# Decays within sub-blocks of 32 tokens, and factors between sub-blocks, in a linear-attention and MLP kernel

## What was changed

cU and Eb shrink from 454 to 268 columns. The exponents for k are kept only relative to the start of the key's own sub-block (128 columns), beside the 128 for r. Six further columns hold, for each feature, the decay between the starts of two sub-blocks. ktil gets four rows of 128 columns (512 in place of 320); the product for each key's own sub-block is written by one instruction to the diagonal (kdiag), and the parts for later sub-blocks i = 3, 2, 1 are made from the diagonal by multiplying with the i decays, each repeated over 32 tokens. The product for rtil comes between the two.

```diff
-KT_OFF = [0, 32, 96, 192]
 KT_SZ = [32, 64, 96, 128]
-R_C = 320
-DEL_C = 448
-EPS_C = 449
-ES_C = 450
-NE = 454
-EST = 456
+R_C = 128
+DEL_C = 256
+EPS_C = 257
+ES_C = 258
+G_C = [0, 262, 263, 265]
+NE = 268
+EST = 268
...
-        for s in range(KT_SZ[i]):
-            U[:, KT_OFF[i] + s] = ind[:, s] - ref
+        for j in range(i):
+            U[:, G_C[i] + j] = (ind[:, j * W - 1] if j else zero) - ref
+        for s in range(i * W, (i + 1) * W):
+            U[:, s] = ind[:, s] - ref
...
-    ktil = sb("ktil", [128, KSL, 320], BF16)
+    ktil = sb("ktil", [128, KSL, 512], BF16)
...
-                                   ktil[64 * u:64 * u + 64, sl, KT_OFF[i]:KT_OFF[i] + sr],
+                                   ktil[64 * u:64 * u + 64, sl, 128 * i:128 * i + sr],
...
-            ins = e.transpose(tbb[:, 128 * k:128 * (k + 1)], ktil[:, k, 192:320], idn[:, :])
+            ins = e.transpose(tbb[:, 128 * k:128 * (k + 1)], ktil[:, k, 384:512], idn[:, :])
...
+    def kdiag(a, b, n):
+        w = ktil[:, a:b, 0:160 * (n - 1)]
+        return bass.AP(w.tensor, w.offset, [w.ap[0], w.ap[1], [160, n], [1, 32]])
...
-        for i in range(NSUB):
-            e.tensor_mul(out=ktil[:, a:b, KT_OFF[i]:KT_OFF[i] + KT_SZ[i]],
-                         in0=kfm[p % 2][:, a:b, t0:t0 + KT_SZ[i]],
-                         in1=Ec[:, a:b, KT_OFF[i]:KT_OFF[i] + KT_SZ[i]]).then_inc(s_kt, 1)
+        e.tensor_mul(out=kdiag(a, b, 4),
+                     in0=kfm[p % 2][:, a:b, t0:t0 + 128].rearrange("q s (i t) -> q s i t", t=32),
+                     in1=Ec[:, a:b, 0:128].rearrange("q s (i t) -> q s i t", t=32)).then_inc(s_kt, 1)
         e.tensor_mul(out=rtil[:, a:b, :], in0=rfm[p % 2][:, a:b, t0:t0 + 128],
                      in1=Ec[:, a:b, R_C:R_C + 128]).then_inc(s_rt, 1)
+        e.wait_ge(s_kt, 8 * c + 4 * hh + 1)
+        for i in (3, 2, 1):
+            dst = ktil[:, a:b, 128 * i:128 * i + 32 * i]
+            e.tensor_tensor(out=dst.rearrange("q s (j t) -> q s j t", t=32), in0=kdiag(a, b, i),
+                            in1=Ec[:, a:b, G_C[i]:G_C[i] + i].unsqueeze(3).broadcast_to(
+                                [128, 4, i, 32]), op=ALU.mult).then_inc(s_kt, 1)
```

## What the kernel has to compute

```python
# attention with a decaying state, heads of 64, one step per token
xn = layernorm(layernorm(x))
w = sigmoid(xn @ Wx @ Ww + bw); k = xn @ Wk; v = xn @ Wv; r = sigmoid(xn @ Wr)
def step(state, inp):
    kt, vt, wt, rt = inp
    state = (1.0 - wt)[..., None] * state + kt[..., None] * vt[..., None, :]
    out = einsum('bhd,bhde->bhe', rt, state)
x = x + layernorm(outs @ Wo)
# then an MLP with int32 weights, scaled in groups of 128
h = layernorm(x) * gamma + beta
w1 = dequant(fc1_q, fc1_scales); w2 = dequant(fc2_q, fc2_scales)
x = x + layernorm(x + 0.5 * (silu(h @ w1 + fc1_bias) @ w2 + fc2_bias))
```

## The kernel as it stood

| | before |
|---|---|
| median of 3 runs | 939.44 us |
| the profiled execution, its own time | 940.37 us |
| its span (slowest core) | 938.8 us |
| TensorE matmul busy | 881.6 us (94%) |
| VectorE busy | 441.4 us (47%) |
| ScalarE busy | 375.4 us (40%) |
| GpSimd busy | 261.9 us (28%) |
| exponentials into Eb | 128 of 546 ns, 62.9 us |
| products into ktil | 32 each of 226, 285, 352 and 419 ns |

### Profiler output for the unedited kernel

One profiled execution on the slowest core, in us unless ns is written; L12 is line 12 of the kernel. 1 busy time (PEld: TensorE's weight loads), 2 busy tenths in 40 slices (PEclk: granted clock), 3 DMA queues, 4 the chain that ended last, 5 costly groups with the idle time before them and its releaser, 6 DMA issues.

```text
span 938.8 us, 18369 instructions; the slowest of 8 cores (934.0 to 938.8 us)
## 1 busy us (share of the span) xinstructions
PE 881.6 (94%) x6204; PEld 470.5 (50%) x6280; DVE 441.4 (47%) x866; ACT 375.4 (40%) x604; POOL 261.9 (28%) x303
## 2 busy tenths in 40 slices
PE   2898879999999999999889999999999999999995
PEld 1645446666666666666444444444444444444442
DVE  4211688888888888777774253200331004300123
ACT  2327544665746565747443401233013321043111
POOL 3435133333333333222220034310242003420041
PEclk9799889999999999999799999999999999999999
DMA  8999754455554545458969962130123101210011
GB/s 247 310 291 299 212 172 147 166 172 172 160 159 165 181 158 158 158 180 261 295 221 309 320 200 90 45 90 1 45 76 85 20 1 46 90 45 0 1 68 45
DMA packets 57559, 137.61 MB, mean 147 GB/s; under 512 B 21978, under 2 KB 22106, under 8 KB 56316
## 3 DMA queue, kind: packets, MB, share of 16 engines
q1 hardware_dynamic: 56972, 136.25, 46.2%
q0 software_dynamic: 64, 0.13, 0.1%
q10 hardware_dynamic: 432, 0.04, 0.0%
HBM read 102.98 MB, written 33.69 MB: 146 GB/s over the span
## 4 chain that ended last, share of the span: by engine, by line
PE 77%; DVE 10%; issue 6%; DMA 3%; ACT 3%; DVEq 0%; POOL 0%; SPq 0%; ACTq 0%; POOLq 0%
PE pb L778 23%; PE up L744 15%; PE op L744 8%; PE pb L611 7%; PE pb L596 7%; PE pb L582 6%; DVE xn_fm L845 3%; DMA wsa<-Wk 3%; PE up L623 2%; PE pb L528 1%; DVE ktil L875 1%; DVE bn L925 1%; DVE xr L920 1%; PE up L638 1%; PE tb L696 1%
## 5 line engine op out<-in xcount | busy, mean ns | idle before, releaser
L778 PE MATMUL pb<-fw,fh 128*128 128x512 bf16 x1004 | 220.6, 379 | 1.1
L778 PEld LDWEIGHTS pb<-fw,fh 128*128 128x128 bf16 x1024 | 100.2, 98 | 120.8
L744 PE MATMUL up<-fxn,fw 128*128 128x512 bf16 x647 | 149.3, 379 | 0.9
L1037 DVE SCALAR_TENSOR_TENSOR ft<-pb,ft 128x512 f32<-128x512 f32 x32 | 22.1, 691 | 236.3 <-PE pb L778 232.1
L744 PEld LDWEIGHTS up<-fxn,fw 128*128 128x128 bf16 x664 | 64.9, 98 | 78.1
L1193 ACT ACTIVATE fh<-up,b1col 128x512 bf16<-128x512 f32 x83 | 57.1, 688 | 102.2 <-PE up L744 102.2
L1209 ACT ACTIVATE fo<-ft,rs 128x1024 f32<-128x1024 f32 (+1 forms) x17 | 20.1, 1188 | 181.6 <-POOL rs L1320 181.6
L1135 ACT ACTIVATE Eb<-up 128x454 bf16<-128x454 f32 x128 | 62.9, 546 | 40.5 <-PE up L623 40.5
L744 PE MATMUL op<-fxn,fw 128*128 128x512 bf16 x325 | 77.2, 379 | 0.2
L1310 POOL TENSOR_SCALAR rs<-mv 128x1 f32<-128x1 f32 x16 | 3.8, 237 | 239.5 <-DVE mv L1047 239.4
L596 PE MATMUL pb<-wM,xn_fm 128*128 128x512 bf16 x241 | 59.2, 386 | 2.0 <-ACT wM L1072 1.2
(11 more groups left out here) (112 smaller groups left out, 1184.2 us busy)
## 6 DMA issues: line engine op xcount, KB each, us to landing
dqi<-q SPq DMA_DIRECT2D x58, 512.0 KB, 5.3
w_d<-dqw SPq DMA_DIRECT2D x48, 256.0 KB, 2.8
xr<-x SPq DMA_DIRECT2D x16, 512.0 KB, 5.4
u_d<-xr SPq DMA_DIRECT2D x16, 512.0 KB, 6.0
fw<-w_d SPq DMA_DIRECT2D x4, 2048.0 KB, 12.6
fu<-u_d SPq DMA_DIRECT2D x16, 512.0 KB, 4.4
out<-fo SPq DMA_DIRECT2D x15, 512.0 KB, 2.9
xb<-x SPq DMA_DIRECT2D x14, 512.0 KB, 3.5
```

The costliest lines, as they stand in the source:

```text
L744: ins = e.matmul(bank, fw1[:, c0:c0 + 128], fx[:, 512 * k:512 * (k + 1)], start=(k == 0), stop=(k == KSL - 1), skip_group_check=True)
L778: ins = e.matmul(pb[i % 4], fh[:, 512 * k + 128 * j:512 * k + 128 * (j + 1)], fw2[:, D * k + 512 * hf:D * k + 512 * (hf + 1)], start=(k == ...
L1037: e.scalar_tensor_tensor(out=tl, in0=pb[i % 4], scalar=0.5, op0=ALU.mult, in1=tl, op1=ALU.add).then_inc(s_t, 1)
```

## Measured

New time over old: 1.0184, so slower.

The changed kernel takes 956.85 us (median of 4 runs, 954.92 to 957.2) against 939.3 us for the kernel before in the same comparison: a ratio of 1.0184, 95% interval 1.0167 to 1.0202. It is slower by 17.5 us.

A forecast was written before the change was run, and what follows sets the result against it. One VectorE stretch sets the slot's pace: 0.82 us more, less 0.28 idle and 0.16 of matmuls, nets +0.38 a slot, 4.2 over eleven slots, about half that in the last ones: +5 us, 944.0 us, range 935 to 949.

The forecast's parts named there:

- 0.82 us a slot: VectorE, three later ktil products: reading one decay 32 times costs 0.41 us more a half, 0.82 us a slot.
- the rate: VectorE: a repeated decay runs at the one-element rate, some 1.04 ns an element against 0.5 where packed.
- the bound: In the 16 slots one VectorE stretch sets the pace, though TensorE is busy 98.50 of 100 us.
- 0.28 goes into idle time: VectorE's stretch has 0.28 us idle, before pev; so 0.82 us more work lengthens it by 0.54.
- 0.16 into shorter matmuls: TensorE: two exponent matmuls ahead of the projection lie outside VectorE's stretch; their shortening saves 0.16 us a slot.
- The other side: Repeated decay runs packed, VectorE's work unchanged: 0.4 us a slot saved, 933 us; chance of faster 0.2.

## Afterwards

### Why the prediction was wrong

- **The main cause of the loss.** Most of the 17.5 us, 14.7, comes from an order. Each slot works through a chunk of 128 tokens in two halves of 4 slices. The product rtil was moved ahead of the last three ktil products, so that rt0, a GpSimd product that reads rtil and Eb from SBUF and waits for rtil, starts while they run; the last of them is then held until rt0 ends. In the first half of each slot the three take 1.95 us, in the second, where rt0 comes later, 1.09. With rt0 made to wait for the last product, and nothing else edited, the kernel took 942.11 us in place of 956.85. In the kernel before, moving rtil ahead and taking the ktil products from the largest down took it from 939.6 to 948.8 us.
- **The account of the change.** Four times are on record: with the repeated decay 956.9 us, and 942.1 with rt0 made to wait; with a packed operand in its place (other factors, for timing alone) 944.2 and 931.7. So the rest of the change, the narrower exponent matmuls and exponentials above all, gives -7.6 us (931.7 against 939.3); the repeated decay +10.4 (942.1 against 931.7); the meeting with rt0 +14.7 (956.9 against 942.1). Taken in the other order the meeting is 12.4 and the repeated decay 12.7. The kernel before took 938.99 to 939.6 us in these comparisons, so each share is uncertain by some half a microsecond. Between the fourth and the fourteenth slot, where the distances repeat, the shares are the same in either order. The mean distance of the first halves was 25.12 us before (170.67 to 421.91), 24.69 with packed operand and late rt0 (164.43 to 411.30), 25.39 with the repeated decay and late rt0 (167.02 to 420.95), 25.54 with packed operand and early rt0 (166.80 to 422.22) and 26.24 after the change (169.72 to 432.16): -0.43, +0.70 and +0.85 us a slot.
- **What failed.** The prediction summed for VectorE "0.82 us a slot", all from the slower rate of the repeated operand. It has no term for the move of rtil, which it put at nothing without a reason, and never asked what the earlier rtil sets free on GpSimd. That term is 1.95 - 1.09 = 0.86 us a slot, as large as the whole rate term. So the direction (slower, chance 0.68) held but the time, 944.0 with a range to 949, did not.
- **What held: the rate.** Predicted 0.41 us a half for the repeated decay; measured 1.09 - 0.69 = 0.40, of which, over both halves, 0.70 of 0.80 us showed in the length of a slot. The Trainium skill, Vector Engine (DVE) Microarchitecture Reference, section 5.1, has one element read repeatedly in a two-source operation with 2-byte operands at the one-element rate, and here the runs agree.
- **What held: the bound.** VectorE's stretch from the statistics of the projection O to the mask (pev) and the copies xn_fm sets the slot once it grows, though TensorE was 98% busy. The forecast was that of 0.82 us more on it 0.28 goes into idle time and 0.16 into shorter matmuls, net 0.38 a slot. With rt0 late the slot grew by 0.27 us (25.39 against 25.12), and the 0.86 of the meeting then came through almost whole, 0.85. In whole times the forecast was 944.0; with rt0 late the kernel took 942.1, some 3 us above the kernel before in place of 4.6. The sum was about right without the meeting, and a little high.
- **The other side was sized right.** The prediction named 933 us, 0.4 us a slot saved, for a packed decay with VectorE's work unchanged; with packed operand and rt0 late it was 931.7, and 0.43 a slot. With the packed operand alone it would have been wrong too: 944.2, since rt0 still caught the last product.
- **The new wait was no cause.** The most conspicuous new line, the first block of the projection Z waiting 14.8 us in all for its PSUM bank, is a symptom. With rt0 late and nothing about the bank edited it fell to 3.8 us. With the residual that frees the bank put ahead of the products, it went and the kernel took 975.8 us: there were waits for pev (21.1 us), ktil and xn_fm instead. That run changed other things as well, so what an earlier free bank would give by itself is not shown.

### What to carry to other kernels

When an instruction is moved forward, ask what its semaphore sets free on GpSimd, and whether VectorE then has products of two SBUF tensors to run: the GpSimd operation should be released only behind them, or beside instructions that read one of their operands from PSUM. A group in which the smallest shape has the longest mean is the sign of it; compare the same line in a place where GpSimd is idle. No wait in the profile names it. And a decay read 32 times in a row about doubled the price per element of a 16-bit product (1.09 us against 0.69 for 768 elements in three instructions); here that cost more than the narrower matmuls and exponentials gave, for even with rt0 late the kernel was 0.4% slower than before.

### What the runs showed of the hardware

- A VectorE product of two 16-bit SBUF tensors and a GpSimd product of two SBUF tensors do not overlap: in the first halves the last VectorE product of 128 elements (0.28 us by itself, 1.14 here) ended 0.16 us after rt0 did (408.92 against 408.76). Which one waits is settled by who started first: when VectorE's dequantising (two SBUF operands) stood first, GpSimd's rt0 took 2.03 us in place of 1.05. These two work on different tiles, so a shared tile is not the reason. The Trainium skill, SBUF — State Buffer, section Who interferes with whom, says that a VectorE instruction with two SBUF inputs contends with a GpSimd instruction that reads SBUF, and that the order of issue decides which of the two blocks. The traces agree in both directions.
- The VectorE instruction that reads one operand from PSUM is not touched: xr beside rt0 took 0.75 us, and 0.74 without it; rt0 took 1.05 beside xr, as it does elsewhere.
- Tiny GpSimd operations suffer too: nm, on one element per partition, took 1.24 us while the dequantising ran, and 0.26 us when it did not meet it. That was in the run with the packed operand, where the dequantising met the operation in front instead: 1.39 us in place of 0.66.
- The packed rate survives a strided layout: three products that read one operand in blocks of 32 elements at a step of 160 took 0.69 us in all, and the product of 512 that writes such blocks took 425 ns on average, against 419 before.
- With the residual put first the granted clock fell too, which adds to that run's time: it was 0.95 and 0.96 in the stretches 200 to 300 and 300 to 400 us, where the kernels before and after had 1.00. From 410 to 412 us it was 0.50, the lower of the two levels, 1.2 and 2.4 GHz, and from 412 to 414 a mean of both, 0.69; sixteen matmuls of 256 columns took 3.31 us there in place of 1.91. TensorE had been busy 0.90 and 1.20 of the 2 us in the two stretches before (406 to 410), with a wait for pev of 1.10 us and one for xn_fm of 0.80. The changed kernel, with one wait of 1.14 us on average in each of 13 slots, kept 1.00.
